# GpSimd's split of Wv waits for the four h_lo subtractions of the first 512 tokens

## What was changed

One wait is put ahead of GpSimd's split of Wv. HC is 4, and the semaphore h_lo counts VectorE's subtractions of that name, eight in all, so the split starts after the fourth.

```diff
             invert_std(2)
             invert_std(3)
 
+            pool.wait_ge(h_lo, HC)
             pool.wait_ge(normed, NT)
             pool.wait_ge(wv_loaded, 16)
             pool.tensor_copy(wvT[0][:], wv_raw[:]).then_inc(wv_hi, 1)
```

## The program it belongs to

```python
xn = _layernorm(x, axis=-1)
q, k, v = xn @ Wq.T, xn @ Wk.T, xn @ Wv.T
s = softmax(q @ k.T / sqrt(512)) @ v
h1, h2 = relu(xn @ W1 + b1), tanh(xn @ Wg1 + bg1)
scores = (h1 @ W2 + b2) * sigmoid(h2 @ Wg2 + bg2)
top = argmax(softmax(scores))          # one of 16 experts per token
g = silu(xn * expert_scales[top] + expert_biases[top])
out = x + s * g
```

## Where the time went without the edit

| | before |
|---|---|
| median of 3 runs | 192.27 us (191.57 to 193.01) |
| profiled execution, its own time | 191.46 us |
| its span (slowest core) | 189.7 us (cores 188.1 to 189.7) |
| TensorE busy | 179.9 us, 95% |
| VectorE busy | 122.4 us, 65% |
| ScalarE busy | 68.9 us, 36% |
| GpSimd busy | 52.2 us, 28% |
| chain that ended last: TensorE, VectorE, DMA | 85%, 7%, 4% |
| TensorE idle before a router matmul, for h_lo | 1.5 us, once |

### Its profile

How to read it: one execution, slowest core, us unless ns; L and a number is a source line. 1 busy time by engine, 2 the same in 40 slices (tenths; PEclk the granted TensorE clock), 3 DMA queues, 4 the chain that set the end, 5 groups by cost and what they waited for, 6 DMA issues and landing times.

```text
span 189.7 us, 2170 instructions; the slowest of 8 cores (188.1 to 189.7 us)
## 1 busy us (share of the span) xinstructions
PE 179.9 (95%) x828; PEld 148.3 (78%) x828; DVE 122.4 (65%) x218; ACT 68.9 (36%) x116; POOL 52.2 (28%) x43
## 2 busy tenths in 40 slices
PE   6599799969999999999999999999999999999993
PEld 5477588758888888888887888888888888888892
DVE  1578998579312176427778788999543999951341
ACT  3425854333234312213351767743320495000000
POOL 1454924930000000083330265420000099400000
PEclk9879999999999999999999999999999999999999
DMA  4999710000000000049992000392000101021111
GB/s 81 324 305 309 262 53 3 0 0 0 3 0 2 0 0 0 3 118 184 239 246 97 3 0 0 60 301 81 5 0 0 55 0 55 5 111 55 55 55 55
DMA packets 7434, 14.84 MB, mean 78 GB/s; under 512 B 1408, under 2 KB 1920, under 8 KB 7296
## 3 DMA queue, kind: packets, MB, share of 16 engines
q1 hardware_dynamic: 6272, 10.52, 17.6%
q0 software_dynamic: 1152, 4.19, 8.9%
HBM read 12.61 MB, written 2.10 MB: 78 GB/s over the span
## 4 chain that ended last, share of the span: by engine, by line
PE 85%; DVE 7%; DMA 4%; POOL 1%; SPq 1%; ACT 1%; issue 0%
PE ps L717 56%; PE ps L827 23%; DMA xn<-x 4%; DVE xn L476 3%; PE ps L787 2%; DVE h_lo L455 2%; DVE st L465 1%; PE ps L729 1%; POOL rstd L302 1%; PE ps L742 1%; PE ps L802 1%; PE ps L809 0%; PE ps L795 0%; ACT h L376 0%; ACT h_hi L355 0%
## 5 line engine op out<-in xcount | busy, mean ns | idle before, releaser
L827 PE MATMUL ps<-V_hi,PT_hi 128*128 128x512 f32 (+1 forms) x72 | 26.6, 370 | 0.0
L827 PE MATMUL ps<-V_hi,PT_lo 128*128 128x512 f32 (+1 forms) x72 | 26.4, 366 | 0.0
L827 PE MATMUL ps<-V_lo,PT_hi 128*128 128x512 f32 (+1 forms) x72 | 26.3, 366 | 0.0
L717 PE MATMUL ps<-yT_hi,xnT_hi 128*128 128x512 f32 x64 | 25.0, 390 | 0.0
L717 PE MATMUL ps<-yT_hi,xnT_lo 128*128 128x512 f32 x64 | 24.9, 389 | 0.0
L717 PE MATMUL ps<-yT_lo,xnT_hi 128*128 128x512 f32 x64 | 24.9, 389 | 0.0
L327 POOL DMA_INDIRECT rows<-expert_table,expert x8 | 8.6, 1081 | 50.0 <-DVE expert L550 41.1
L340 POOL TENSOR_TENSOR total<-total,st_keys 128x512 f32<-128x512 f32 x12 | 18.7, 1556 | 8.8 <-ACT st_keys L403 7.6
L388 ACT ACTIVATE st_keys<-ps 128x512 f32<-128x512 f32 x16 | 9.6, 598 | 26.4 <-PE ps L717 26.4
L455 DVE TENSOR_TENSOR PT_lo<-st_keys,PT_hi 128x512 fp32r<-128x512 f32 x16 | 18.7, 1184 | 0.0
L455 DVE TENSOR_TENSOR h_lo<-h,h_hi 128x512 fp32r<-128x512 f32 x8 | 8.8, 1103 | 12.6 <-ACT h_hi L355 12.6
(11 more groups left out here) (105 smaller groups left out, 358.0 us busy)
## 6 DMA issues: line engine op xcount, KB each, us to landing
xres<-x SPq DMA_DIRECT2D x1, 2048.0 KB, 10.6
out<-xres SPq DMA_DIRECT2D x7, 256.0 KB, 2.0
wk_raw<-Wk SPq DMA_DIRECT2D x4, 256.0 KB, 6.3
xn<-x SPq DMA_DIRECT2D x2, 512.0 KB, 8.0
w1g_raw<-W1g SPq DMA_DIRECT2D x4, 256.0 KB, 10.1
xn<-x SPq DMA_DIRECT2D x1, 1024.0 KB, 12.0
wv_raw<-WvT SPq DMA_DIRECT2D x1, 1024.0 KB, 11.2
wq_raw<-Wq SPq DMA_DIRECT2D x3, 256.0 KB, 7.1
```

Of the source, the lines that this page charges most:

```text
L717: mm = pe.matmul(dst, stat(a, k), mov(m, k), start=(k == 0 and s == 0), stop=(k == KC - 1 and s == 2))
L827: mm = pe.matmul(dst, PT[n][a][:, c, first:first + P], V[m][:, c, cols], start=(c == 0 and s == 0), stop=(c == NT - 1 and s == 2))
```

## Timing with the edit

The edit saved 1.0% of the run time.

| | before | after |
|---|---|---|
| median | 192.25 us (6 runs) | 190.28 us (189.72 to 190.70, 6 runs) |
| ratio after / before | | 0.990, 95% interval 0.9866 to 0.9934 |
| profiled execution, its own time | 191.46 us | 190.51 us |
| its span (slowest core) | 189.7 us | 188.7 us (cores 185.9 to 188.7) |
| VectorE busy | 122.4 us | 119.2 us |

The changed kernel takes 1.0% less, or 1.9 us (1.3 to 2.6 us). The kernel before was timed three times more beside the changed one; the ratios in this document leave out one disturbed execution of it, of 211.93 us, and one, of 215.24 us, of the last experiment's kernel.

A forecast was written before the change was run, and what follows sets the result against it. The prediction took TensorE matmuls to bound the kernel where the change acts. Removing the hold of 1.65 to 1.75 us, and nothing else, gave 192.27 - 1.7 = 190.6 us, range 189.8 to 191.5 us.

The forecast's parts named there:

- The size of the hold: At TensorE's router matmuls after the last y matmul: waiting for the fourth h_lo costs 1.65 to 1.75 us, which disappears.
- All of it reaches the end: On TensorE's chain of waits, about 29 to 187 us: the whole 1.65 to 1.75 us shortens the kernel.
- The third h_lo gives nothing: VectorE's third h_lo subtraction, 1.43 us, costs almost nothing before the change and so gives nothing back.
- The delayed split is free: GpSimd's split, moved to about 37.6 to 44.6 us, costs nothing: its result is first awaited at about 77 us.
- The strongest other side: VectorE's PSUM readers beside the split are stopped like h_lo: new hold of 2.6 us against 1.7 us won, 193.2 us.
- The prediction's sign against it: Beside the earlier GpSimd subtractions, four xnT_lo on VectorE took 2.47 us, 0.62 us each, not slowed.

The follow-up runs named there:

- the last experiment's kernel: The kernel before with no wait added and GpSimd's WvT_lo subtraction cut into four 128x512 instructions in place of one 128x2048; 191.03 us, ratio 0.990.

## Afterwards

### Why the prediction was right

**Main cause.** VectorE's fourth subtraction h_lo = h - h_hi, both inputs in SBUF, stood still while GpSimd's 128x2048 subtraction WvT_lo ran: 3.26 us instead of 0.69 us. TensorE's router matmuls wait for it, so the matmul stream that sets the kernel's time stopped for 1.65 us. With the extra wait GpSimd starts 0.07 us after that subtraction has ended, and the stop is gone. Three edits of the kernel before show it. Delaying WvT_lo alone, with the cast left early, gave the whole gain (ratio 0.989). Cutting WvT_lo into four instructions with no delay gave it too (0.990), with the subtraction at 1.20 us. Waiting for the third h_lo only, so that the fourth began 0.44 us into WvT_lo, made it 4.65 us long and the kernel 1.5% slower (ratio 1.015).

**The size of the hold: right.** The prediction took 1.65 us from the start of the last y matmul (38.28 us) to that of the router matmul (40.16 us), less the ordinary 0.23 us, and 0.1 us for a slow matmul behind the gap. The trace after has 1.73 us less between the third and the fourth router matmul and 0.09 us less behind it, 1.82 us in all against the forecast of 1.7 us. The hold was 1.65 to 1.69 us on each of the eight cores before and none after, so whichever core is slowest, the gain counts.

**All of it reaches the end: right.** The prediction had the whole hold on the path that sets the end. TensorE alone is the chain of waits from there to about 186 us in both traces. Timed, the gain was 1.9 us (1.3 to 2.6 us), 190.28 us against 190.6 us forecast. The forecast put 0.67 on a change within 1% and 0.30 on more; the ratio came out at 0.990, on the border between the two, and its interval covers both.

**The third h_lo gives nothing: right.** The third of these subtractions lay beside GpSimd's cast WvT_hi. With the change it fell from 1.43 to 0.69 us, but with the cast left early, and so this subtraction at 1.48 us, the kernel was as fast (ratio 0.989 against 0.990); on the slowest core TensorE lost less than 0.1 us by it.

**The delayed split is free: right.** GpSimd's WvT_lo ended at 44.97 us, and GpSimd then waited 34.7 us for its next work.

**The strongest other side, that VectorE's PSUM readers would be stopped as h_lo was: it did not happen.** A yT_lo (0.69 us), two xnT_lo (1.29 us) and eight transposes (2.68 us) ran beside WvT_lo at the durations they had with GpSimd idle. The prediction's sign against it, four xnT_lo at 0.62 us each beside earlier GpSimd subtractions, held.

**By the Trainium skill,** SBUF — State Buffer, section "SBUF: two separate sides", VectorE and GpSimd share one pair of SBUF ports by an exclusive lock, held for a whole instruction, and a VectorE instruction with two SBUF inputs needs it against a GpSimd instruction that reads SBUF. The traces agree: the subtraction ended 0.55 us after the GpSimd instruction ahead of it in three kernels (40.11 and 39.56 us before, 40.96 and 40.41 us with the wait for the third, 38.53 and 37.97 us with the four pieces), and the readers with one input in PSUM were not stopped.

**What the sum would have missed one step further.** With GpSimd waiting for the third h_lo only, the expectation counted the longer hold alone, 1.4 us, and the kernel lost 2.6 us by the medians, 2.9 us by the ratio. The hold was 3.12 us, 1.47 us more than before, as expected. Left out was the clock: on three of eight cores of the profiled execution it fell to 1.2 GHz, at the end of the hold or within about 1.5 us behind it, and that made the next stretch of work on the slowest core 2.84 us longer than before. Behind the 1.65 us hold of the kernel before all eight cores of the profiled execution kept 1.00, so the removal of that hold gave back no clock there. Over all executions the mean clocks say the same: below 0.993 on 25 of 120 cores with the hold and on 9 of 48 with the change.

### What to carry to other kernels

When a VectorE instruction with both inputs in SBUF is several times longer than its like, look for the GpSimd instruction that ran when it began: here it always ended 0.55 us or so after that one. Where the result feeds TensorE, either start the long GpSimd instruction behind it, if GpSimd has slack, or cut it into pieces short enough for VectorE's slack. Here the pieces were 1.3 us, the subtraction began with 0.64 us of one left, and TensorE asked 1.6 us after it began. Both ways gave the same 1%. By an estimate from these numbers, a start at the very beginning of a piece would give 1.3 + 0.55 = 1.85 us, about 0.2 us late, so the four pieces leave little to spare. A wait put one instruction too early is worse than none: one h_lo earlier turned 1.9 us won into 2.6 to 2.9 us lost.

### What the runs showed of the hardware that was not expected

A TensorE hold of 3.12 us, where the hold before was 1.65 us, was followed by half clock on one of eight cores for about 6 us and for less on two others, at identical instruction streams and equal holds. The same wait in the program thus cost cores between 0 and 2.84 us beyond its own length. Where the clock fell is known from one profiled execution only. The mean clocks show that it was no accident of that one: with the 3.12 us hold they are below 0.993 on 24 of 32 cores in four executions, with the 1.65 us hold on 25 of 120. Some of these lows lie elsewhere (cores 1 and 5 of the same profiled execution lost clock before 25 us). What picks the cores stays open.
